# Attention block: five positional taps on GpSimd, value copies on ScalarE, second norm and fill moved, tail written out

**Profiler page.** One profiled execution on the slowest core, in us unless ns is written; L12 is line 12 of the kernel. 1 busy time (PEld: TensorE's weight loads), 2 busy tenths in 40 slices (PEclk: granted clock), 3 DMA queues, 4 the chain that ended last, 5 costly groups with the idle time before them and its releaser, 6 DMA issues. The chain is left out here.

```text
span 276.1 us, 6285 instructions
## 1 busy us (share of the span) xinstructions
PE 219.0 (79%) x2424; PEld 138.4 (50%) x2424; DVE 189.2 (69%) x521; ACT 130.0 (47%) x326; POOL 35.3 (13%) x64
## 2 busy tenths in 40 slices
PE   0388898755599869988739995699889959998963
PEld 0246674424375646677516753345544634464641
DVE  2563433457689599198994866774868597779892
ACT  1025268822254467899700232466457355633510
POOL 1832000000100100000012440490020010000000
PEclk9997899997599999999977999789979999999985
DMA  6910000000000000000000005344024005400011
GB/s 226 419 45 2 1 0 4 0 0 2 0 0 0 4 0 0 2 1 5 1 0 2 2 2 119 71 102 93 5 71 110 15 0 118 113 22 23 2 28 48
DMA packets 8237, 11.46 MB, mean 42 GB/s; under 512 B 1552, under 2 KB 7824, under 8 KB 7952
## 3 DMA queue, kind: packets, MB, share of 16 engines
q1 hardware_dynamic: 8208, 11.07, 14.1%
HBM read 4.77 MB, written 1.05 MB: 21 GB/s over the span
## 5 line engine op out<-in xcount | busy, mean ns | idle before, releaser
L1456 ACT ACTIVATE region<-psum 128x512 f32<-128x512 f32 x32 | 19.0, 594 | 23.9 <-PE psum L717 23.6
L1192 DVE TENSOR_REDUCE smax<-psum 128x8 f32<-128x512 f32 x32 | 21.9, 684 | 11.2 <-PE psum L707 11.1
L1450 ACT ACTIVATE region<-region 128x512 f32<-128x512 f32 x32 | 20.1, 628 | 19.4 <-DVE region L1199 19.4
L1508 POOL TENSOR_TENSOR small<-small 128x4 f32<-128x4 f32 x8 | 8.1, 1018 | 150.6 <-DVE small L837 150.6
L717 PEld LDWEIGHTS psum<-const,region 128*128 128x128 f32 x128 | 14.3, 145 | 19.4 <-issue 10.2
L689 PE MATMUL psum<-region,w 128*32 128x512 f32 x160 | 23.0, 648 | 1.1 <-ACT v_pad L1435 1.0
L1199 DVE TENSOR_TENSOR region<-psum,smax 128x512 f32<-128x512 f32 x32 | 22.0, 688 | 0.6
L717 PE MATMUL psum<-const,region 128*128 128x128 f32 x128 | 21.1, 289 | 1.5 <-ACT region L1456 1.5
L735 PE MATMUL psum<-region 128*64 128x18 f32 x512 | 20.5, 214 | 0.0
L735 PEld LDWEIGHTS psum<-region 128*64 128x64 f32 x512 | 17.4, 137 | 5.2 <-issue 5.2
L641 PE MATMUL psum<-xn_pad,weight 64*64 64x256 f32 x288 | 17.9, 385 | 0.0
(11 more groups left out here) (171 smaller groups left out, 468.6 us busy)
## 6 DMA issues: line engine op xcount, KB each, us to landing
region<-v_pad SPq DMA_DIRECT2D x64, 80.0 KB, 2.1
weight<-weight_in SPq DMA_DIRECT2D x1, 1568.0 KB, 10.9
const<-const_in SPq DMA_DIRECT2D x1, 1042.0 KB, 7.6
X<-x SPq DMA_DIRECT2D x4, 256.0 KB, 4.4
out<-xn_pad SPq DMA_DIRECT2D x16, 64.0 KB, 2.0
weight<-weight_in SPq DMA_DIRECT2D x1, 918.0 KB, 5.1
const<-const_in SPq DMA_DIRECT2D x1, 64.0 KB, 3.3
param<-param_in SPq DMA_DIRECT2D x1, 43.0 KB, 2.5
```

The lines of the kernel that those rows point to most:

```text
L1192: v.tensor_reduce(smax[:, w, :], src, X_AXIS, ALU.max).then_inc(smax_ready, 1)
L1450: a.activation(e3[:, u % NE, :], s_sub[:, u % NE, :], ACT.Exp, scale=HD ** -0.5).then_inc(e3_ready, 1)
L1456: a.activation(e3T[:, u % NE, :], bank(where[("e3T", u)]), ACT.Copy).then_inc(e3T_ready, 1)
```

**Old kernel.**

| quantity | value |
|---|---|
| median of 3 runs | 276.28 us |
| lowest, highest | 276.17, 278.89 us |
| profiled execution: its span | 276.1 us |
| TensorE matmul busy | 219.0 us (79%) |
| VectorE busy | 189.2 us (69%) |
| ScalarE busy | 130.0 us (47%) |
| GpSimd busy | 35.3 us (13%) |

**Computes.**

```python
qk = conv1x1_bn(x, w_qk, ...); vv = conv1x1_bn(x, w_v, ...)
pp = bn(depthwise_conv5x5(vv, w_pe), ...)                       # the positional term
# 4 areas of 64 tokens per image, 8 heads of 8 channels
attn = softmax(einsum('bhdn,bhdm->bhnm', q, k) * 8 ** -0.5)
o = einsum('bhdm,bhnm->bhdn', v, attn)
return conv1x1_bn(o + pp, w_proj, ...)
...
x = x + _L3_conv_ref(_gn(x), ...)
```

**Modification.** The five lowest taps of a pair run on GpSimd as five products of 128x512 and four adds into `low`; VectorE then adds `low` to the matmuls' sum once per pair. The two value copies per tile go to ScalarE. The last statistics and the second group's norm go from ahead of the loop to its steps 1 to 7, and part of the last convolution (`het`) follows the first scores. The fill of the values' buffer with zeros and ones goes to an early place in GpSimd's list, in a part of memory that is free then. The steps after the loop are written out in their own order. The PSUM banks are shared out anew.

```diff
-             ("stats3", 0, 1), ("het", 1, 1, 0, 3), ("start3",), ("het", 1, 1, 3, 9), ("stats3", 1, 1)]
+             ("stats3", 0, 1), ("het", 1, 1, 0, 3), ("start3",), ("het", 1, 1, 3, 6)]
...
-            ring.update(S=[0, 1, 2, 3], T=[4], M=[5], pos=[6], o=[7])
+            ring.update(S=[0, 3, 4, 7], T=[1], M=[5], pos=[6], o=[2], v0=[7])
...
 # TensorE
             scores3(0)
+            het(1, 1, 6, 9)
+            block3_v(0, "M")
             pe.wait_ge(diag_ready, 3)
-            for w in range(NT + STEPS_MORE):
+            for w in range(NT):
...
+                if w == 3:
+                    group_means(3, 1, "o")
...
+            probs_T(NT - 2)
+            values3(NT - 4)
+            back3(5)
+            probs_T(NT - 1)
+            values3(NT - 3)
+            back3(6, "o")
+            values3(NT - 2)
+            out3(5)
+            values3(NT - 1)
+            out3(6, "pos")
+            back3(7, "T")
+            out3(7, "o")
...
 # VectorE
-            def values_in(t):
...
-            def tap(t, i):
...
-                v.scalar_tensor_tensor(out=a, in0=win, scalar=pe_w[:, 5 * PE_ROWS + i:5 * PE_ROWS + i + 1], in1=prev,
-                                       op0=ALU.mult, op1=ALU.add).then_inc(done_sem, 1)
+            def positions(j):
+                dve.wait_ge(pe_mm, j + 1)
+                dve.wait_ge(low_ready, (ND - 1) * (j + 1))
+                if j >= 2:
+                    dve.wait_ge(opp_ready, 2 * j - 2)
+                s = 2 * (j % 2)
+                v.tensor_tensor(acc[:, s:s + 2, :].rearrange("p s n -> p (s n)"), bank(where[("pe", j)]),
+                                low[:, 2 * j:2 * j + 2, :].rearrange("p t n -> p (t n)"), ALU.add).then_inc(acc_ready, 1)
...
+                softmax_max(w)
+                if w >= 9 and w % 8 == 1:
+                    positions(w // 8 - 1)
+                softmax_in(w)
+                if w == 1:
+                    stats3(1, 1)
                 if w == 2:
-                    norm(3, 1)
+                    gn_variance(3, 1)
+                if w == 3:
+                    gn_coefs(3, 1)
+                if w in (4, 5, 6, 7):
+                    gn_apply(3, w, xn3[:, w, :])
+            normalise(6)
+            add_out3(4)
+            add_pos(5)
+            positions(3)
+            add_out3(5)
+            add_pos(6)
+            normalise(7)
+            add_out3(6)
+            add_pos(7)
+            add_out3(7)
...
 # ScalarE
+            def values_in(t):
+                act.wait_ge(va_mm, t + 1)
...
+                    a.activation(dst[:, :, :, hh, 0:8], src[half, :, :, hh, :], ACT.Copy).then_inc(va_ready, 1)
...
+            het_out(1, 1)
             for w in range(NT + 2):
...
+                if w < 2:
+                    values_in(w)
...
+                    if r8 == 6:
+                        values_in(2 * (j + 1))
+                if 1 <= j < CH and r8 == 0:
+                    values_in(2 * j + 1)
...
 # GpSimd
+            def lower_taps(j, first, beyond):
+                pair = slice(2 * j, 2 * j + 2)
+                total = low[:, pair, :].rearrange("p t (y x) -> p t y x", y=W)
+                for i in range(first, beyond):
+                    dy, dx = DVE_TAPS[i]
+                    win = v_pad[:, pair, dy:dy + W, dx:dx + W]
+                    part = low_part[:, i % 2, :, :].rearrange("p t (y x) -> p t y x", y=W)
+                    w_i = pe_w[:, 5 * PE_ROWS + i:5 * PE_ROWS + i + 1]
+                    g_.tensor_scalar(total if i == 0 else part, win, w_i, None, ALU.mult).then_inc(low_product, 1)
+                    if i:
+                        pool.wait_ge(low_product, ND * j + i + 1)
+                        if i > 1:
+                            pool.wait_ge(low_ready, (ND - 1) * j + i - 1)
+                        g_.tensor_tensor(total, total, part, ALU.add).then_inc(low_ready, 1)
             values_twice(0)
+            lower_taps(0, 0, 2)
             gn_power(3, 1)
-            for t in range(NP):
-                shifted_input(t)
             for j in range(CH):
+                lower_taps(j, 2 if j == 0 else 0, ND)
                 if j + 1 < CH:
                     values_twice(j + 1)
+                shifted_input(2 * j)
+                shifted_input(2 * j + 1)
```

More of the change, by code:

```diff
@@ L67 @@
 QUADRANTS = [(b, p) for b in range(2) for p in range(2)]
-STEPS_MORE = 13
 DVE_TAPS = [(dy, dx) for dy in range(PE_ROWS, 5) for dx in range(5)]
@@ L260, in program @@
         ctxT = pairs(C)
+        l1_end = used[0]
         mix, mix2 = e_l[0], e_l[1]
@@ L268, in program @@
         km = take(2 * 4 * 512).rearrange("p (s t h m) -> p s t h m", s=2, t=8, h=HG)
-        va = take(NT * 144).rearrange("p (t b h e) -> p t b h e", t=NT, b=2, h=HEADS, e=9)
         NE = 4
@@ L273, in program, with values_of @@
         e3T = take(NE * 512).rearrange("p (r n) -> p r n", r=NE)
+        VA_COLS = NT // 2 * 144
+        va_at = (used[0], used[0] + AREA_COLS // 2)
+        assert used[0] >= l1_end and va_at[0] + VA_COLS <= AREA_COLS // 2
+        va_half = [region[:, at:at + VA_COLS].rearrange("p (t b h e) -> p t b h e", t=NT // 2, b=2, h=HEADS, e=9) for at in va_at]
+        def values_of(t):
+            return va_half[t // NG][:, 4 * (t % NG):4 * (t % NG) + 4, :, :, :]
+        used[0] = AREA_COLS // 2
         ob = take(2 * 256).rearrange("p (s a c) -> p s a c", s=2, a=2)
@@ L280, in program @@
         v_twice = take(8 * 2 * AP_).rearrange("p (t r m) -> p t r m", t=8, r=2)
+        low = take(NP * HW).rearrange("p (t n) -> p t n", t=NP)
+        low_part = take(4 * HW).rearrange("p (s t n) -> p s t n", s=2, t=2)
+        assert used[0] <= va_at[1]
         x_loaded = [sem(f"x_loaded{j}") for j in range(CH)]
@@ L293, in program @@
                  "amax_ready arec_ready att_ready cw_mm mix_ready y1out_mm  "
-                 "het_mm q3_mm q3_ready kv3_mm k3_ready km_ready kms_ready v3_ready twice_ready va_mm va_ready pe_mm acc_start acc_step "
+                 "het_mm q3_mm q3_ready kv3_mm k3_ready km_ready kms_ready v3_ready twice_ready va_mm va_ready pe_mm acc_ready low_product low_ready "
                  "s_mm smax_ready ssub_ready e3_ready e3T_mm e3T_ready o_mm orec_ready ob_ready oT_mm opp_ready "
@@ L304, in program @@
          amax_ready, arec_ready, att_ready, cw_mm, mix_ready, y1out_mm,
-         het_mm, q3_mm, q3_ready, kv3_mm, k3_ready, km_ready, kms_ready, v3_ready, twice_ready, va_mm, va_ready, pe_mm, acc_start, acc_step,
+         het_mm, q3_mm, q3_ready, kv3_mm, k3_ready, km_ready, kms_ready, v3_ready, twice_ready, va_mm, va_ready, pe_mm, acc_ready, low_product, low_ready,
          s_mm, smax_ready, ssub_ready, e3_ready, e3T_mm, e3T_ready, o_mm, orec_ready, ob_ready, oT_mm, opp_ready,
@@ L645, in het @@
                     last.then_inc(het_mm, 1)
-            ring.update(S=[0, 1, 2, 3], T=[4], M=[5], pos=[6], o=[7])
-            claimed.update(S=0, T=0, M=0, pos=0, o=0)
+            ring.update(S=[0, 3, 4, 7], T=[1], M=[5], pos=[6], o=[2], v0=[7])
+            claimed.update(S=0, T=0, M=0, pos=0, o=0, v0=0)
             def queries3(j, kind="M"):
@@ L685, in block3_pos @@
                     pe.wait_ge(v4_ready[j % 2], 16 * 16 * (j // 2 + 1))
-                    claim(pe, ("pe", j), acc_start, 2 * j + 2, "pos")
+                    claim(pe, ("pe", j), acc_ready, j + 1, "pos")
                 n = where[("pe", j)]
@@ L726, in values3 @@
                     pe.wait_ge(va_ready, 2 * t + 2)
-                    claim(pe, ("o", t), ob_ready, t + 1, "o")
+                    claim(pe, ("o", t), ob_ready, t + 1, "S" if t == NP - 1 else "o")
                 dst = bank(where[("o", t)])[:, 0:AREA * 72].rearrange("p (a b h e) -> p a b h e", a=2, b=2, h=HEADS)
@@ L736, in values3, with back3 @@
                                       e3T[:, w % NE, at + 64 * c:at + 64 * c + 64],
-                                      va[:, 4 * t + 2 * a2 + c, 1 - b, h:h + 2, :].rearrange("p h e -> p (h e)"),
+                                      values_of(t)[:, 2 * a2 + c, 1 - b, h:h + 2, :].rearrange("p h e -> p (h e)"),
                                       start=True, stop=True)
                 last.then_inc(o_mm, 1)
-            def back3(t):
+            def back3(t, kind="M"):
                 pe.wait_ge(ob_ready, t + 1)
-                n = claim(pe, ("oT", t), opp_ready, t + 1, "M")
+                n = claim(pe, ("oT", t), opp_ready, t + 1, kind)
                 for a2 in range(2):
@@ L747, in back3, with out3 @@
                 last.then_inc(oT_mm, 1)
-            def out3(t):
+            def out3(t, kind="M"):
                 pe.wait_ge(opp_ready, t + 1)
-                n = claim(pe, ("y3out", t), yout_ready, t + 1, "M" if t < NP - 2 else "S")
+                n = claim(pe, ("y3out", t), yout_ready, t + 1, kind)
                 mm(bank(n, 0, HW), wt("pW"), opp[:, t % 2, :], start=True, stop=True).then_inc(y3out_mm, 1)
             def start3():
-                keys_values3(0, "o")
```

(65 more changed lines are left out.)

**Predicted.** The prediction took TensorE and VectorE to bound the loop in turn, VectorE setting the pace from 245 to 255 us. Its sum was 276.3 - 4 (loop) - 3 (tail) - 2 (start) = 267.3 us, range 261 to 275 us.

**After the run.** The kernel now needs 4.1% less time.

| quantity | before | changed |
|---|---|---|
| median | 277.25 us (4 runs, 276.17 to 278.89) | 266.67 us (4 runs, 265.27 to 273.19) |
| ratio, 95% interval | | 0.9589 [0.9526, 0.9652] |
| profiled execution: span | 276.1 us | 263.9 us |
| TensorE matmul busy | 219.0 us | 211.2 us |
| VectorE busy | 189.2 us | 168.3 us |

The changed kernel is 4.1% faster. Runs in which the clock was lower (here the one of 273.19 us) are left out of the ratios and kept in the medians. The profiled execution of the changed kernel was itself timed at 266.07 us.

What follows compares the result with a forecast made beforehand.

Steps and rivals of the forecast that it cites:

- The loop: Softmax loop: VectorE sets the pace; freeing it returns TensorE's idle 1.2 us in each of four pairs, less new waits: 4 us.
- The tail: After the last softmax step: half of about ten remaining taps of 0.48 us and one serial round go: 3 us.
- The start: Ahead of the loop: the first softmax steps no longer wait for the last statistics: 2 us.
- The risk: GpSimd in the loop: nine double-length operations some 16.4 us, near 20 us with copies and shifts; fits a 23 us pair.
- The losing case: GpSimd's products and adds half as long again, 28 us a pair: whole about 286 us; slower by over 1% had 0.14.

**Why the prediction was right.**

The forecast was 267.3 us and the kernel took 266.67 us (before: 277.25 us). The main cause is that VectorE was relieved at the few places where TensorE waited for it, which the runs with parts put back show. Of the 10.7 us that the traces show saved from the last block's first norm to the end, 5.1 lie in the loop (from the second pair's first scores to the last copy of a transpose), 2.9 in the tail and 2.7 in the start (from that norm to the second pair's first scores). The forecast had 9 us for the three. Another 1.5 us of the profiled executions lie ahead of that norm, where unchanged code scatters by up to 4.4 us with the granted clock; they are no gain of the change. Putting the taps of three pairs and the value copies back on VectorE returned 3.8 us of the loop's 5.1, putting only the last pair's taps back returned 2.65 us of the tail's 2.9, and putting only the first two tiles' value copies back made the start 3.1 us longer. The mechanism was the one forecast; that the terms came out so near is in part luck, as the points below show.

- *The loop: VectorE and TensorE bound in turn, and TensorE's idle 1.2 us in 10, read from 245 to 255 us, is what freeing VectorE can return; 4 us for four pairs.* Right in mechanism. In size 3.8 us came back from VectorE, but over the three pairs that the loop stretch holds, so the near agreement is partly luck; the loop as a whole gained 5.1 us. The trace also shows where in the pair. In the changed kernel, from one set of scores (half a pair's softmax steps) to the next it takes 12.41 us in the halves that hold no border of two pairs, and with taps and copies back on VectorE it is again 12.41 us there: TensorE sets that half (from 200 to 210 us, inside one of them, it is busy all 10 us in the changed kernel). In the halves with the border it is 9.07, 10.24 and 9.70 us changed, and 10.39, 12.04 and 10.40 us with both back on VectorE. At the last border, where the forecast read its 1.2 us, the gain was 0.70 us; at the other two it was 1.32 and 1.80 us. All of the 3.8 us comes from the borders, where a value copy, taps, a normalisation and the adds meet between two softmax steps.
- What the forecast did not see is that the two parts count only together: with the taps alone back the loop took 0.56 us more, with the copies alone 1.50 us, with both 3.82 us. Each alone mostly fits into the room at the border; together they do not.
- *The tail: half of the ten remaining taps and one serial round go; 3 us.* Measured 2.94 us, and 2.65 us of it came back with the last pair's taps (and the place of one normalisation) alone.
- *The start: the first softmax steps no longer wait for the last statistics; 2 us.* The term that was named was sized well: with the order of the start alone put back it took 1.9 us more. That the start as a whole came out near (2.67 us) is luck, since it is a sum of three terms, of which the forecast named one. The value copies of the first two tiles, moved to ScalarE, are worth 3.1 us, a term that was missing: put back on VectorE the second tile's copies stand behind the third step's maximum and subtraction, TensorE stands 2.1 us for the PSUM bank that they free, and its granted clock from 175 to 180 us is then 0.67 in place of 1.00, so that it is at 1.2 GHz for part of the time. Against that stands a new wait of 1.3 us: the second pair's values queue on GpSimd behind the first pair's taps, and with the first three pairs' taps taken off GpSimd the start was 1.31 us shorter. Put back one by one, these sum to 3.7 us. With the taps and the copies put back together the start grew by 0.9 us; with the order's 1.9 us that makes 2.8 us, close to the 2.67 us measured.
- *The risk: GpSimd needs some 16.4 us a pair for the nine operations, near 20 us with the rest, and a pair lasts about 23 us.* That it fits was right, and the term was too large, because it took every operation for twice a product of 128x256 (0.92 us). A product of 128x512 took 1.58 us and an add 1.27 us, so 13.0 us for the nine, and with copies and shifts (4 x 0.41 + 2 x 0.92 us) 16.5 us for a pair of about 22 us. The losing case, products and adds half as long again, did not come; only the first pair's queue was felt.
- Still open in its cause are 1.3 us of the loop: before the change it took 70.61 us, with both parts back 69.32. Before the change the granted clock was 0.77 and 0.89 from 200 to 210 us, where a step of positional matmuls took 1.60 us instead of 1.09 and a set of scores 2.01 us instead of 1.12, together 1.4 us. The difference lies in the two halves that hold these steps (10.90 and 13.44 us before, 10.39 and 12.41 us with both parts back) and in no other half; the piece behind the last scores was 0.2 us shorter before. So the lower clock there accounts for the gap in the trace; what made the clock fall before the change was not isolated. The new bank layout and TensorE's tail order were not tried by themselves.
- The early fill of the values' buffer gave nothing that the trace shows: GpSimd's power operations of the two norms around the old place of the fill are 10.04 us apart before and 10.03 us after. This was read from the traces and not run.

**What to carry to other kernels.**

An engine that is not full on average (VectorE: 69% before) can still hold the pace at the few steps where several of its duties meet; look at the time between two equal events (here from one set of scores to the next), half by half, and the halves that stay constant tell which engine is at its limit. Undo parts singly and in pairs: two parts that cost 0.6 and 1.5 us alone cost 3.8 us together, and four copies of 0.43 us cost 3.1 us at the start, where TensorE needed the PSUM bank that they free. When work goes to an idle engine, look at what already stood in that engine's queue behind it.

**What the runs showed of the hardware.**

The time ahead of the last block was not the same from run to run, though the path there is the same in all kernels but for the place of the fill. The last block's first norm came at 158.84 to 163.25 us, and the order follows the mean granted clock from 20 to 160 us: 0.93 for 158.84 and 159.16 us, 0.91 for 159.99 to 160.32 us, 0.90 for 160.98 us, 0.87 for 163.19 and 163.25 us. What lets the clock fall in one run and not in another was not found, but 4.4 us of whole time go with it; differences of 1 to 2 us between kernels could only be read from the stretches behind that point.

While GpSimd filled the buffer before the change, VectorE's four products from memory to memory took 4.69 us (timeline of the kernel before):

```profile
151.24 3.94 POOL L1535 MEMSET region<- 128x4608 f32 x1
...
151.60 4.69 DVE L853 TENSOR_SCALAR xn_pad<-X,small 128x256 f32<-128x256 f32 x4
```

With the fill moved away they take 1.38 us (timeline of the changed kernel):

```profile
150.12 1.38 DVE L876 TENSOR_SCALAR xn_pad<-X,small 128x256 f32<-128x256 f32 x4
```

The Trainium skill, page "SBUF — State Buffer", section "Who interferes with whom", says that VectorE in a two-port mode and GpSimd share one pair of ports and that the one that issues later is blocked for the whole instruction of the other. The trace agrees: 3.3 us were lost beside a fill of 3.94 us, all in the first product, which took 3.72 us and ended just after the fill. It cost nothing in the whole: TensorE was busy throughout from 149.81 to 156.25 us.

Beside GpSimd's taps VectorE's subtraction and maximum of the softmax, which read PSUM, kept their lengths (0.69 and 0.68 us, before and after the change), while one of the second norm's products of 128x256, from memory to memory, took 1.00 us in place of 0.41.

On GpSimd a product with one tensor input (1.58 us for 128x512, read as shifted windows) took longer than an add with two (1.27 us), and a 128x256 product (0.92 us) longer than a copy of that size (0.41 us). The add is 1.9 times as long as VectorE's add of that shape, which reads one input from PSUM (0.68 us). The Trainium skill, page "GPSIMD Engine Reference", section "Engine selection", gives a factor of about two for two inputs and about full rate for one input. The trace agrees on the first. On the second it agrees for copies (0.41 us for 128x256; VectorE's copies of 64x256 from PSUM took 0.42 us) and not for products with a scalar per partition (0.92 us for 128x256 against 0.41 us on VectorE), and the measurement decides.
